# Mixture-of-experts layer in a fused transformer: the gated bias as one single-pass product over gate rows loaded twice

## The chip, the core and the metric

The kernel runs on one core of a Trainium2 chip. The metric is the device time of one execution in microseconds; lower is better. Engines in the profile's rows: PE is TensorE's matmuls, PEld its weight loads, DVE VectorE, ACT ScalarE, POOL GpSimd, SP SyncE (SPq its DMA issues).

## What is computed

Tokens are made from 128 images and texts (96 tokens of 64 channels each), then come a convolution, a mixture of eight experts, an attention and a second mixture. The change concerns the first mixture, for each normalised token row:

```python
logits = tokens @ router_w.T
probs = softmax(logits)
rw, re = top_k(probs, 2)
rw = rw / rw.sum(-1)
combine = zeros((N, E)).at[arange(N)[:, None], re].set(rw)
out = tokens
for e in range(8):
    h = gelu(tokens @ w1[e] + b1[e])
    y = h @ w2[e] + b2[e]
    out = out + combine[:, e:e + 1] * y
```

The part `combine[:, e] * b2[e]`, summed over experts, is the gated bias: a product of the gates (8 rows, one for each expert) with the 8x64 matrix `b2`.

## The kernel before

The program is a sequence of stages with a barrier between them: `tokens` (to 88 us in the profile), `route` (normalisation, logits and choice of experts, to 170 us), `experts` (its last product at 335 us), `attention`, `last_layer`. Each engine has its own instruction list and the engines meet at semaphores.

`experts` works on 32 groups (`NG`) of four images, 384 token columns each (`GT`). Channels lie on the partitions; the activations `xs` hold a rounded high part and a rest, 64 rows each. In a body for group g, TensorE runs for each of four chunks c (two experts each, 128 hidden rows) `up` (two single-pass products of 384 columns with `up_high` and `up_low`, into `ex_up`) and `spread` (one product that copies the gates of two experts over 128 rows, into `ex_gate`). Ahead of the third chunk it runs `residual` for group g - 1, which starts the accumulation in `ex_down`; behind the four chunks come `turn_back` (group g - 2), `down` (group g - 1) and `turn` (group g - 4). ScalarE takes the gelu of each chunk (`hidden`, semaphore `activated`), copies `ex_down` to `expert_sum` and the turned rows to `ln_turned`; VectorE multiplies `hidden` by the gates (`gated`) and does the next normalisation; GpSimd has its reciprocal root. `ex_up` has two buffers, so the third `up` waits until the first gelu of the group has ended.

Two halves of a group (even and odd images of a pair, `of_half`, 192 columns each, `GH`) go to the two halves of the rows of `ex_down`. A tile of type fp32r holds values rounded to the precision of one pass; a product of such tiles is single-pass. In float32 a product is full-precision and shows as two recorded pieces. The gates come in rounded parts too: rows 0 to 7 of `gate_stage` are the high parts, rows 8 to 15 the rests, rows above are zero. SyncE loads them two groups ahead, in a ring of four buffers, and stores `xn` and `xt` for the attention.

The bodies run from -2 to 34; those of 6 to 29 are a loop that steps by four, with the addresses of DRAM and of `h` and `xs` worked out in registers; the others are unrolled. In body 3 TensorE and VectorE also finish the choice of experts for the last quarter of the tokens (`choice_turn`, `choice_low`), whose earlier steps VectorE does in bodies 0 to 2.

Of the kernel before, what the change touches and what calls it, by code (L numbers as in the profile page):

```python
# [6 lines left out]
F32 = mybir.dt.float32  # L7
# [10 lines left out]
D = 64  # L18
NMAP = 7
NE = 8  # L20
# [6 lines left out]
WEIGHT_LOADS = 19  # L27
# [129 lines left out]
def tokens(nc, sb, pb, sem, A, P):  # L157
# [12 lines left out]
    with ExitStack() as tmp:  # L170
# [56 lines left out]
        for s in range(2):  # L227
# [10 lines left out]
                    (P["up_bias"][:, :], A["L0_ffn_b1"].rearrange("(k two) f -> (two f) k", two=2)),  # L238
                    (P["down_bias"][0:NE, :], A["L0_ffn_b2"]), (P["down_bias"][NE:2 * NE, :], A["L0_ffn_b2"])]
        assert len(weights) == WEIGHT_LOADS  # L240

        with nc.Block() as block:
# [27 lines left out]
            def _(pool):  # L270
# [8 lines left out]
                nc.gpsimd.memset(P["down_bias"][:, :], 0.0).then_inc(bias_cleared, 1)  # L279
# [338 lines left out]
def route(nc, sb, pb, sem, A, P):  # L618
# [10 lines left out]
    with ExitStack() as tmp:  # L629
# [27 lines left out]
        sel_cleared = sem("sel_cleared")  # L657
        hb = halves(P["h"][:, :], B)
        loaded = P["weights_loaded"]

        with nc.Block() as block:
# [96 lines left out]
            def _(pool):  # L758
                nc.gpsimd.memset(C.half[:, :], 0.5).then_inc(C.half_set, 1)
                for t in range(NRG):  # L760
# [15 lines left out]
                    if t == 4:  # L776
                        pool.wait_ge(sel_cleared, 1)
                        nc.gpsimd.tensor_copy(P["sel"][0:2 * NE, :], P["sel_raw"][:, :])
# [131 lines left out]
def experts(nc, sb, pb, sem, A, P):  # L910
# [4 lines left out]
    with ExitStack() as tmp:  # L915
# [33 lines left out]
        loads_of = lambda g, r: (g - r) * (32 // RING) + 32  # L949
# [6 lines left out]
        with nc.Block() as block:  # L956
            @block.sync
            def _(sp):
                def load(g, r, edge):
                    if at_least(edge, -2, RING):  # L960
                        sp.wait_ge(downed, g - (RING - 1))
                    for i in range(2):
                        sp.dma_start(gate[r][i * NE:(i + 1) * NE, :].bitcast(F32),
                                     P["gates"][i, bass.ds(g, 1)].rearrange("o e b t -> (o e) (b t)")
                                     ).then_inc(gate_loaded[r], 16)
# [34 lines left out]
            def _(pe):  # L1000
# [17 lines left out]
                def residual(g, edge):  # L1018
                    if at_least(edge, 1, 1):
                        pe.wait_ge(copied, g)  # L1020
                    x = P["xs"][:, bass.ds(g * GT, GT)]
                    nc.tensor.matmul(ps_down[:, 0:GH], P["stack_ident"][:, :], of_half(x, 1), start=True, stop=False,
                                     skip_group_check=True)
                    nc.tensor.matmul(ps_down[0:D, 0:GH], P["stack_ident"][:, D:2 * D], of_half(x, 0), start=False,
                                     stop=False, skip_group_check=True)

                def down(g, r, edge):
                    for s in range(2):
                        nc.tensor.matmul(ps_down[side(s), 0:GH], P["down_bias"][:, :],
                                         of_half(gate[r][:, :].bitcast(F32), s), start=False, stop=False,  # L1030
                                         skip_group_check=True)
                    for c in range(CH):
                        pe.wait_ge(gated_ready, g * CH + (c + 1))
                        for s in range(2):
                            last = nc.tensor.matmul(ps_down[side(s), 0:GH], P["down"][:, c * D:(c + 1) * D],
                                                    of_half(cols(gated[r % 2], c), s), start=False, stop=(c == CH - 1),
                                                    skip_group_check=True)
                    last.then_inc(downed, 1)
# [25 lines left out]
                def body(g, r, edge):  # L1064
                    q = r % 2
                    for c in range(CH):
# [3 lines left out]
                        if c == CH // 2 and within(edge, 1):  # L1070
                            residual(g - 1, edge)
# [734 lines left out]
def program(nc, A):  # L1806
# [4 lines left out]
    with ExitStack() as ctx:  # L1811
# [3 lines left out]
        def sem(name):  # L1815
# [6 lines left out]
            down=sb("down", [128, CH * D]), up_bias=sb("up_bias", [128, CH]), down_bias=sb("down_bias", [128, D]),  # L1822
# [18 lines left out]
        for name, shape in (("wq_raw", [128, D * HEADS]), ("wk_raw", [128, D * HEADS]), ("wv_raw", [128, D * HEADS]),  # L1841
                            ("wo_raw", [D, HEADS * D]), ("up_raw", [128, NE * D]), ("sel_raw", [2 * NE, CH * 128]),
                            ("stack_raw", [128, 2 * D]), ("centre", [128, 128])):
# [86 lines left out]
```

## Time and profile before

| | |
|---|---|
| three runs | 874.22, 874.47, 876.54 us (median 874.47) |
| the profiled execution | 871.14 us, its span 869.3 us |
| TensorE / VectorE / ScalarE busy | 90% / 67% / 54% of the span |
| mean granted TensorE clock | 0.934 |

The span runs from the first to the last instruction; the profiled execution's own time is 1.8 us longer. Busy time of TensorE counts overlapping pieces once, and the ends of its matmuls are modelled, so distances between starts are the safer reading. The granted clock is given as a share of 2.4 GHz.

### The profile page before, as it was taken

To read this page: it belongs to the slowest core of one execution; us is meant where nothing else is said; L and a number is where in the kernel's file an instruction comes from. 1 tells how busy PE (TensorE), PEld (TensorE's weight loads), DVE (VectorE), ACT (ScalarE), POOL (GpSimd) and SP (SyncE) were. 2 spreads that over 40 slices of the span, in tenths; PEclk is the share of its full clock that TensorE was granted. 3 is DMA by queue.
4 is the path that set the end of the run, shared out by engine and by line. 5 is a ranking of instruction groups with operands and counts; after the bars stand their busy time and mean duration, and the time that the engine had idled before them with its cause. 6 is when DMAs were issued, how large, how long until landed. Compare 5 with 4: busy or idle time off the path is not lost. (4 is left out here: it accounts for less than half of the span.)

```text
span 869.3 us, 19958 instructions
## 1 busy us (share of the span) xinstructions
PE 782.9 (90%) x5634; PEld 576.2 (66%) x5634; DVE 580.9 (67%) x1454; ACT 468.8 (54%) x1096; POOL 220.9 (25%) x342
## 2 busy tenths in 40 slices
PE   6989545699999992999999999999979999999996
PEld 3769445578888881445454454454438999999996
DVE  1886677288888882355555555555555888888886
ACT  4871444266666661555555655555545555565553
POOL 3451744102222223411111111111121223232232
PEclk9999655599999996899999999999997999999999
DMA  9910233301211124222122222222110111111111
GB/s 178 204 20 2 56 91 88 87 21 42 47 46 46 45 49 95 64 60 78 54 68 68 54 72 64 54 72 63 46 32 11 31 34 27 36 27 36 27 27 36
DMA packets 109183, 49.14 MB, mean 57 GB/s; under 512 B 92855, under 2 KB 108299, under 8 KB 109148
## 3 DMA queue, kind: packets, MB, share of 16 engines
q1 hardware_dynamic: 108548, 48.61, 24.1%
q8 instruction: 18, 0.29, 0.1%
q14 instruction: 17, 0.14, 0.1%
q10 hardware_dynamic: 312, 0.08, 0.1%
q0 software_dynamic: 288, 0.02, 0.0%
HBM read 29.01 MB, written 13.37 MB: 49 GB/s over the span
## 5 line engine op out<-in xcount | busy, mean ns | idle before, releaser
L1372 ACT ACTIVATE attn<-at_scores 96x768 f32<-96x768 f32 x128 | 96.4, 802 | 38.1 <-PE at_scores L1296 38.1
L104 POOL TENSOR_TENSOR ln_variance<-ln_power,norm_consts 96x4 f32<-96x4 f32 x64 | 16.1, 252 | 370.8 <-DVE ln_power L98 370.8
L1410 DVE COPY xm<-at_xm 128x384 f32<-128x384 f32 x64 | 35.7, 557 | 105.9 <-PE at_xm L1282 105.9
L1296 PE MATMUL at_scores<-xm,x_scored 64*96 64x384 f32 x512 | 99.6, 508 | 3.4 <-issue 2.7
L1303 PE MATMUL at_ax<-attn,x_tokens 96*64 96x384 f32 x512 | 95.3, 493 | 0.0
L1414 DVE COPY attn_x<-at_ax 128x384 f32<-128x384 f32 x128 | 70.7, 555 | 34.6 <-PE at_ax L1303 31.2
L1130 DVE TENSOR_TENSOR gated<-hidden,ex_gate 128x384 f32<-128x384 f32 x128 | 68.8, 550 | 26.9 <-ACT hidden L1093 15.1
L1611 PE MATMUL la_y<-down_low,hidden_high 128*128 128x256 f32 (+1 forms) x384 | 83.2, 298 | 0.0
L1611 PE MATMUL la_y<-down_high,hidden_high 128*128 128x256 f32 (+1 forms) x384 | 78.3, 286 | 0.4 <-DVE chosen_output L1752 0.4
L1611 PE MATMUL la_y<-down_high,hidden_low 128*128 128x256 f32 (+1 forms) x384 | 77.9, 285 | 0.0
L1093 ACT ACTIVATE hidden<-ex_up,up_bias 128x384 f32<-128x384 f32 x128 | 69.1, 578 | 6.3 <-PE ex_up L1007 4.4
L1752 DVE TENSOR_REDUCE chosen_output<-la_y 128x64 f32<-128x512 f32 x96 | 66.2, 690 | 6.7 <-PE la_y L1630 2.3
L1296 PEld LDWEIGHTS at_scores<-xm,x_scored 64*96 64x96 f32 x512 | 38.1, 161 | 49.0 <-issue 44.6
L107 POOL TENSOR_TENSOR ln_rstd<-ln_variance,norm_consts 96x4 f32<-96x4 f32 x64 | 64.2, 1003 | 5.0
L1282 PE MATMUL at_xm<-x_projected,score 64*128 64x384 f32 x256 | 54.4, 502 | 11.3 <-DMA x_projected<-xt_dram 10.6
L1611 PEld LDWEIGHTS la_y<-down_high,hidden_high 128*128 128x128 f32 x384 | 62.3, 191 | 0.6 <-issue 0.6
L1303 PEld LDWEIGHTS at_ax<-attn,x_tokens 96*64 96x64 f32 x512 | 31.0, 136 | 44.6 <-ACT attn L1372 17.7
L1679 ACT ACTIVATE marks<-logits_now,largest_logit 128x8 fp32r<-128x8 f32 x96 | 28.9, 301 | 58.2 <-DVE largest_logit L1741 58.2
L1611 PEld LDWEIGHTS la_y<-down_high,hidden_low 128*128 128x128 f32 x384 | 60.0, 190 | 0.0
L1611 PEld LDWEIGHTS la_y<-down_low,hidden_high 128*128 128x128 f32 x384 | 59.4, 192 | 0.0
L1569 POOL TENSOR_TENSOR logits_less_max<-logits_now,largest_logit 128x24 f32<-128x24 f32 x32 | 14.8, 463 | 137.0 <-DVE marks L1744 137.0
L1330 PE MATMUL at_ax<-attn_x,value 128*64 128x192 f32 x512 | 48.7, 332 | 1.0 <-DVE attn_x L1414 1.0
(187 smaller groups left out, 1731.0 us busy)
## 6 DMA issues: line engine op xcount, KB each, us to landing
x_projected<-xt_dram SPq DMA_DIRECT2D x64, 96.0 KB, 2.4
x_scored<-xt_dram SPq DMA_DIRECT2D x64, 96.0 KB, 2.4
image<-in_x SPq DMA_DIRECT2D x8, 441.0 KB
xs<-ln_high SPq DMA_DIRECT2D x32, 96.0 KB, 2.3
xs<-ln_low SPq DMA_DIRECT2D x32, 96.0 KB, 2.3
xn_dram<-ln_out SPq DMA_DIRECT2D x32, 96.0 KB, 1.7
xt_dram<-ln_turned SPq DMA_DIRECT2D x64, 48.0 KB, 2.0
x_tokens<-xn_dram SPq DMA_DIRECT2D x32, 96.0 KB, 2.1
```

Source lines behind the costliest of these rows:

```text
L107: nc.gpsimd.tensor_tensor(L.rstd[q][:, :], L.variance[q][:, :], consts[0][:, 0:L.nb], ALU.pow).then_inc(L.rstd_ready, 1)
L1093: nc.scalar.activation(cols(hidden, c), ps_up[c % 2][:, 0:GT], ACT.Gelu, bias=P["up_bias"][:, c:c + 1]).then_inc(activated, 1)
L1130: nc.vector.tensor_tensor(cols(gated[q], c), cols(hidden, c), ps_gate[c][:, 0:GT], ALU.mult).then_inc(gated_ready, 1)
L1282: last = nc.tensor.matmul(ps_m[:, bank(s)], P["score"][side(s), k * 128:(k + 1) * 128], xp[q][side(s), :], start=True, stop=True)
L1296: last = nc.tensor.matmul(ps_s[b % 2][0:T, bank(s)], x[q][side(s), b * T:(b + 1) * T], mv, start=True, stop=True)
L1303: last = nc.tensor.matmul(ps_x[BANK_OF[b]][side(s), 0:CH * T], xt[q][:, b * D:(b + 1) * D], attn[b][:, s * CH * T:(s + 1) * CH * T], start ...
L1330: last = nc.tensor.matmul(ps_x[0][side(s), 0:GT // 2], P["value"][:, k * D:(k + 1) * D], rhs, start=(k == 0), stop=(k == CH - 1))
L1372: nc.scalar.activation(attn[b][:, :].rearrange("p (s n) -> p s n", s=2), ps_s[b % 2][0:T, :].rearrange("p (s n) -> p s n", s=2)[:, :, 0:CH ...
L1410: nc.vector.tensor_copy(m[q][:, k * GT:(k + 1) * GT], ps_m[:, bank(0)]).then_inc(even_copied, 1)
L1414: nc.vector.tensor_copy(ax[q][:, b * CH * T:(b + 1) * CH * T], ps_x[BANK_OF[b]][:, 0:CH * T]).then_inc(kept, 1)
L1611: last = nc.tensor.matmul(ps_y[t][:, 2 * a:2 * a + b - a], h[q][:, tokens], w[:, c * WIDE + a:c * WIDE + b], start=(i == 0), stop=False, s ...
L1752: nc.vector.tensor_reduce(halves(y[q][:, t * D:(t + 1) * D], 2), ps_y[t][:, :].rearrange("p (s n) -> p s n", s=2)[:, :, 0:256].rearrange(" ...
```

## The change

The bias `b2` is loaded into a float32 tile `bias_raw` in the right half of its columns, four times (twice 8 rows at row 0, twice at row 32), the rest is zero. In `route`, GpSimd rounds the whole tile to `down_bias` (now 128 columns, fp32r) behind the seventh group's normalisation, and behind the ninth's replaces rows 32 to 63 by what the rounding left out. SyncE loads the gates of a group twice, at rows 0 to 15 and 32 to 47 of `gate_stage`, with four DMAs in place of two. So one single-pass product has gates (high and rest) times bias (rounded) and gates times the bias's rest. The two full-precision products in `down` go, and two single-pass ones come into `residual`: one with 128 weight columns for the second half of the group (the left 64 are zero), one with 64 for the first.

```diff
-WEIGHT_LOADS = 19
+WEIGHT_LOADS = 21
+GATE_COPY = 32
...
-                    (P["down_bias"][0:NE, :], A["L0_ffn_b2"]), (P["down_bias"][NE:2 * NE, :], A["L0_ffn_b2"])]
+        weights += [(P["bias_raw"][at + i * NE:at + (i + 1) * NE, D:2 * D], A["L0_ffn_b2"]) for at in (0, GATE_COPY) for i in range(2)]
...
-                nc.gpsimd.memset(P["down_bias"][:, :], 0.0).then_inc(bias_cleared, 1)
+                nc.gpsimd.memset(P["bias_raw"][:, :], 0.0).then_inc(bias_cleared, 1)
...
+                    if t == 6:
+                        pool.wait_ge(sel_cleared, 2)
+                        pool.wait_ge(rstd_ready, t + 1)
+                        nc.gpsimd.tensor_copy(P["down_bias"][:, :], P["bias_raw"][:, :]).then_inc(bias_rounded, 1)
+                    if t == 8:
+                        pool.wait_ge(bias_rounded, 1)
+                        pool.wait_ge(rstd_ready, t + 1)
+                        low = P["down_bias"][GATE_COPY:2 * GATE_COPY, :]
+                        nc.gpsimd.tensor_tensor(low, P["bias_raw"][GATE_COPY:2 * GATE_COPY, :], low.bitcast(F32),
+                                                ALU.subtract).then_inc(bias_rounded, 1)
+                        pool.wait_ge(bias_rounded, 2)
...
-        loads_of = lambda g, r: (g - r) * (32 // RING) + 32
+        loads_of = lambda g, r: (g - r) * (64 // RING) + 64
...
-                    for i in range(2):
-                        sp.dma_start(gate[r][i * NE:(i + 1) * NE, :].bitcast(F32),
-                                     P["gates"][i, bass.ds(g, 1)].rearrange("o e b t -> (o e) (b t)")
-                                     ).then_inc(gate_loaded[r], 16)
+                    for at in (0, GATE_COPY):
+                        for i in range(2):
+                            sp.dma_start(gate[r][at + i * NE:at + (i + 1) * NE, :].bitcast(F32),
+                                         P["gates"][i, bass.ds(g, 1)].rearrange("o e b t -> (o e) (b t)")
+                                         ).then_inc(gate_loaded[r], 16)
...
+                    nc.tensor.matmul(ps_down[:, 0:GH], P["down_bias"][:, :], of_half(gate[r][:, :], 1), start=False,
+                                     stop=False, skip_group_check=True)
                     nc.tensor.matmul(ps_down[0:D, 0:GH], P["stack_ident"][:, D:2 * D], of_half(x, 0), start=False,
                                      stop=False, skip_group_check=True)
+                    nc.tensor.matmul(ps_down[0:D, 0:GH], P["down_bias"][:, D:2 * D], of_half(gate[r][:, :], 0),
+                                     start=False, stop=False, skip_group_check=True)
 
                 def down(g, r, edge):
-                    for s in range(2):
-                        nc.tensor.matmul(ps_down[side(s), 0:GH], P["down_bias"][:, :],
-                                         of_half(gate[r][:, :].bitcast(F32), s), start=False, stop=False,
-                                         skip_group_check=True)
```

TensorE, a body of the experts' stage before, from the second chunk's `spread` to `turn` (`stack_ident` is the residual, `expert_sum` is `turn_back`, `gated` is `down`, `ln_out` is `turn`; one instruction of full precision shows as two pieces in the trace):

```order
L1015 MATMUL ex_gate<-gate_stage,sel 128x384
L1022 MATMUL ex_down<-xs,stack_ident 128x192
L1024 MATMUL ex_down<-xs,stack_ident 64x192
L1005 MATMUL ex_up<-xs,up_high 128x384
...
L1049 MATMUL ex_misc<-ident,expert_sum 96x128 x2
L1029 MATMUL ex_down<-gate_stage,down_bias 64x192 x2
L1035 MATMUL ex_down<-gated,down 64x192 x8
L1060 MATMUL ex_misc<-ident,ln_out 128x96 x2
```

and the same stretch of the changed kernel:

```order
L1029 MATMUL ex_gate<-gate_stage,sel 128x384
L1036 MATMUL ex_down<-xs,stack_ident 128x192
L1038 MATMUL ex_down<-gate_stage,down_bias 128x192
L1040 MATMUL ex_down<-xs,stack_ident 64x192
L1042 MATMUL ex_down<-gate_stage,down_bias 64x192
L1019 MATMUL ex_up<-xs,up_high 128x384
...
L1063 MATMUL ex_misc<-ident,expert_sum 96x128 x2
L1049 MATMUL ex_down<-gated,down 64x192 x8
L1074 MATMUL ex_misc<-ident,ln_out 128x96 x2
```

The bias has moved from the head of `down`, behind the third and fourth chunks, to between and behind the residual's two products, ahead of the third chunk.

SyncE's issues at the start of the stage and in the first unrolled bodies, before:

```order
L963 DMA gate_stage<-gates_dram 8x384 x12
L614 DMA gates_dram<-choice_gates_high 128x96 x2
L614 DMA gates_dram<-choice_gates_low 128x96 x2
L963 DMA gate_stage<-gates_dram 8x384 x2
L981 DMA xn_dram<-ln_out 96x256
```

and in the changed kernel:

```order
L977 DMA gate_stage<-gates_dram 8x384 x24
L615 DMA gates_dram<-choice_gates_high 128x96 x2
L615 DMA gates_dram<-choice_gates_low 128x96 x2
L977 DMA gate_stage<-gates_dram 8x384 x4
L995 DMA xn_dram<-ln_out 96x256
```

Each group's two loads have become four of the same size, ahead of the stores of `xn` and `xt` of that body.

## Rows read from the trace of the kernel before

**Rows 1.** Stretch, length, busy PE, PEld, DVE, ACT, POOL (counts), granted clock, DMA share, GB/s.
```profile
200.00:315.00 115.00, 115.00 (x918) 96.03 (x916) 94.44 (x218) 73.69 (x169) 28.76 (x48) 1.00 0.20 47
```

**Rows 2.** Waits, 200 to 315 us: who for whom, total, times, longest (us).
```profile
PEld ex_down L1029 <- issue: 4.4, 24, 0.2
...
PEld ex_up L1005 <- ACT hidden L1093: 0.2, 1, 0.2
```

**Rows 3.** TensorE in order of time: start, length, name, count.
```profile
225.48 0.39 PE L1060 MATMUL ex_misc<-ident,ln_out 96*128 96x96 f32 x2
...
228.49 0.55 PE L1029 MATMUL ex_down<-gate_stage,down_bias 128*64 128x192 f32 x4
228.86 1.47 PE L1035 MATMUL ex_down<-gated,down 128*64 128x192 f32 x16
230.26 0.39 PE L1060 MATMUL ex_misc<-ident,ln_out 96*128 96x96 f32 x2
```

**Rows 4.** The same group in order of time, gelu and weight loads.
```profile
226.37 0.58 ACT L1093 ACTIVATE hidden<-ex_up,up_bias 128x384 f32<-128x384 f32 x1
...
226.80 0.14 PEld L1024 LDWEIGHTS ex_down<-xs,stack_ident 128*64 128x64 f32 x1
...
227.01 0.19 PEld L1005 LDWEIGHTS ex_up<-xs,up_high 128*128 128x128 f32 x1
...
227.12 0.19 PEld L1007 LDWEIGHTS ex_up<-xs,up_low 128*128 128x128 f32 x1
```

**Rows 5.** Weight loads at the head of a turn of the loop.
```profile
221.94 0.13 PEld L1024 LDWEIGHTS ex_down<-xs,stack_ident 128*64 128x64 f32 x1
222.23 0.19 PEld L1005 LDWEIGHTS ex_up<-xs,up_high 128*128 128x128 f32 x1 [0.15 <-ACT hidden L1093]
222.34 0.19 PEld L1007 LDWEIGHTS ex_up<-xs,up_low 128*128 128x128 f32 x1
```

**Rows 6.** Weight loads around group 0's residual.
```profile
177.52 0.13 PEld L1024 LDWEIGHTS ex_down<-xs,stack_ident 128*64 128x64 f32 x1
...
177.60 0.19 PEld L1005 LDWEIGHTS ex_up<-xs,up_high 128*128 128x128 f32 x1
...
177.71 0.19 PEld L1007 LDWEIGHTS ex_up<-xs,up_low 128*128 128x128 f32 x1
```

**Rows 7.** Busy time while the last choice is made; columns as in rows 1.
```profile
176.80:188.10 11.30, 9.73 (x74) 7.86 (x73) 10.73 (x25) 6.77 (x16) 0.00 (x0) 1.00 0.02 4
```

**Rows 8.** The start of the experts' stage, in order of time.
```profile
172.15 2.69 SPq L963 DMA_DIRECT2D gate_stage<-gates_dram  x8
...
174.03 0.26 PEld L1015 LDWEIGHTS ex_gate<-gate_stage,sel 128*128 128x128 f32 x1 [0.46 <-DMA gate_stage<-gates_dram]
```

**Rows 9.** SyncE's issues in the loop, in order of time.
```profile
226.48 1.41 SPq L986 DMA_DIRECT2D xt_dram<-ln_turned  x2
228.15 0.75 SPq L963 DMA_DIRECT2D gate_stage<-gates_dram  x2
229.16 0.34 SPq L981 DMA_DIRECT2D xn_dram<-ln_out  x1
231.17 1.40 SPq L986 DMA_DIRECT2D xt_dram<-ln_turned  x2
```

**Rows 10.** Groups of GpSimd instructions: busy us, mean ns, idle before.
```profile
L1453 POOL TENSOR_TENSOR up_low<-up_raw,up_high 128x256 fp32r<-128x256 f32 x1 | 0.7, 722 | 0.1
L775 POOL CAST stack_ident<-stack_raw 128x128 fp32r<-128x128 f32 x1 | 0.5, 452 | 0.0
```

**Rows 11.** GpSimd behind the seventh and the ninth rstd of `route`.
```profile
112.44 0.20 POOL L763 TENSOR_TENSOR ln_mean_square<-ln_mean_square,norm_consts 96x8 f32<-96x8 f32 x1 [3.32 <-DVE ln_mean_square L672]
...
120.94 0.20 POOL L763 TENSOR_TENSOR ln_mean_square<-ln_mean_square,norm_consts 96x8 f32<-96x8 f32 x1 [0.87 <-DVE ln_mean_square L672]
```

**Rows 12.** Last weights issued (durations in ns, first and last start).
```profile
L267 SPq DMA_DIRECT2D down_bias<-in_L_ffn_b x2: 297/352/408, 44.4 to 44.8; - x2
```

**Rows 13.** Their first reader, TensorE, same columns.
```profile
L337 PE MATMUL tok_ps<-ident,wq_raw x8: 421/421/426, 60.6 to 62.1; 128*64 128x128 f32 x8
```

More of the change, by code:

```diff
@@ L237, in tokens @@
                      A["L0_ffn_w2"].rearrange("(k two) f c -> (two f) k c", two=2)),
-                    (P["up_bias"][:, :], A["L0_ffn_b1"].rearrange("(k two) f -> (two f) k", two=2)),
-                    (P["down_bias"][0:NE, :], A["L0_ffn_b2"]), (P["down_bias"][NE:2 * NE, :], A["L0_ffn_b2"])]
+                    (P["up_bias"][:, :], A["L0_ffn_b1"].rearrange("(k two) f -> (two f) k", two=2))]
+        weights += [(P["bias_raw"][at + i * NE:at + (i + 1) * NE, D:2 * D], A["L0_ffn_b2"]) for at in (0, GATE_COPY) for i in range(2)]
         assert len(weights) == WEIGHT_LOADS
@@ L657, in route @@
         sel_cleared = sem("sel_cleared")
+        bias_rounded = sem("bias_rounded")
         hb = halves(P["h"][:, :], B)
@@ L777, in _ @@
                         pool.wait_ge(sel_cleared, 1)
-                        nc.gpsimd.tensor_copy(P["sel"][0:2 * NE, :], P["sel_raw"][:, :])
+                        nc.gpsimd.tensor_copy(P["sel"][0:2 * NE, :], P["sel_raw"][:, :]).then_inc(sel_cleared, 1)
+                    if t == 6:
[9 more added lines that the diff above has]
+                        pool.wait_ge(bias_rounded, 2)
             @block.sync
@@ L1016, in spread, with residual @@
                                      start=True, stop=True).then_inc(gate_spread, 1)
-                def residual(g, edge):
+                def residual(g, r, edge):
                     if at_least(edge, 1, 1):
@@ L1070, in body @@
                         if c == CH // 2 and within(edge, 1):
-                            residual(g - 1, edge)
+                            residual(g - 1, (r - 1) % RING, edge)
                         if within(edge, 0):
@@ L1821, in program @@
             router=sb("router", [128, 2 * NE]), stack_ident=sb("stack_ident", [128, 2 * D], F32R),
-            down=sb("down", [128, CH * D]), up_bias=sb("up_bias", [128, CH]), down_bias=sb("down_bias", [128, D]),
+            down=sb("down", [128, CH * D]), up_bias=sb("up_bias", [128, CH]), down_bias=sb("down_bias", [128, 2 * D], F32R),
             sel=sb("sel", [128, CH * 128], F32R),
@@ L1842, in program @@
                             ("wo_raw", [D, HEADS * D]), ("up_raw", [128, NE * D]), ("sel_raw", [2 * NE, CH * 128]),
-                            ("stack_raw", [128, 2 * D]), ("centre", [128, 128])):
+                            ("stack_raw", [128, 2 * D]), ("centre", [128, 128]), ("bias_raw", [128, 2 * D])):
             P[name] = sb(name, shape)
```

## The prediction

> **What bounds the kernel now.** I read first the busy time by stretches. In the loop of the experts' stage (200 to 315 us) TensorE is busy all the time, at a granted clock of 1.00, that is 2.4 GHz; VectorE is at 94.4 of 115 us, ScalarE at 73.7 [rows 1]. The waits of the same stretch agree: the weight loads wait for another engine once, 0.2 us; the other entry, 4.4 us in 24 pieces of 0.18 before L1029, is put down to issue [rows 2]. So time taken off TensorE here should shorten the stage, unless another chain lies right beneath it. The order in time gives the length of a group: from one `turn` (L1060, 225.48) to the next (230.26), 4.78 us [rows 3]. 32 groups run in this way, the residuals of 24 (groups 5 to 28) in the loop that steps by four.
>
> A busy TensorE still hides a wait, since a load is recorded when it is let go. In the group at 226.8 us the load for the third `up` (L1005) starts at 227.01, 0.21 behind the one before it (L1024, 226.80). The group's first gelu runs 0.58 us from 226.37, to 226.95: the load waits for `activated`, and goes 0.05 us behind it [rows 4]. In the group at 221.9, the first of a turn of the loop, the wait is long enough to be named: 0.15 us for ScalarE [rows 5]. Where nothing is waited for, the L1024 load at 177.52 is followed by L1005 at 177.60 and L1007 at 177.71 [rows 6]. So the change puts its new products exactly where TensorE has a little time to spare, and the question is how much.
>
> **The change part by part.** *Removed from `down`.* Four recorded pieces of L1029 stand ahead of sixteen of L1035. The first starts at 228.49, L1035 at 228.86 [rows 3]: 0.37 us. Part of that is the start of such a chain, as are the 0.18 us of idle before it [rows 2]; L1035 will pay both once it comes first. The sixteen pieces of L1035 take 1.47 us, they start in pairs (the two halves at once), and the last piece lasts 0.33, so a pair costs (1.47 - 0.33)/7 = 0.163 us. L1029 is two pairs: **0.326 us a group** saved, 0.37 at most.
>
> *Added to `residual`.* Two single-pass products of 192 columns, one with 128 weights and one with 64. No row has them, but the rows beside them are of the same form. Behind a load of 128 weights the next load starts 0.11 us later (L1005 to L1007, 227.01 to 227.12 and 177.60 to 177.71), behind the 64-weight L1024 with its 192 columns 0.08 to 0.09 us (177.52 to 177.60) [rows 4, 6]. I lay the new chain from the place of the L1024 load: bias of 128 weights, +0.11 L1024, +0.09 bias of 64, +0.09 L1005, +0.11 L1007, in all 0.40 us from that place to the L1007 load. Before, the same distance is 0.32 (226.80 to 227.12), at the head of a turn of the loop 0.40 (221.94 to 222.34), and 0.19 without a wait (177.52 to 177.71) [rows 4 to 6]. So the cost is 0.08, 0.00 or 0.21 us, since the wait for the gelu is swallowed: L1005's load would be due at 226.80 + 0.29 = 227.09, behind the 227.01 at which it is let go now. Bounds of the unknown: nothing beyond the wait (0.00) from below; from above the full recorded length of both loads, as if none overlapped, 0.19 + 0.14 [rows 4], less the 0.12 of the wait, 0.21. I take the distances between starts, as they are what the engine keeps up in these rows.
>
> The Trainium skill, "TensorE: Matmul & The Clock Gate", section "LDWEIGHTS (loading the stationary operand)", has a load last its number of columns over 1.2 GHz, 107 ns for 128 and 53 for 64, whatever the rows used. The trace agrees on the 128 (0.11 us); by that page the 64-weight pair would be bound by its 192 columns, 0.08 us each, the chain would be 0.38 us and the sum 0.4 us better.
>
> *Sum over groups.* Loop, 18 groups: 0.326 - 0.08 = 0.245 each, 4.4 us. Loop, the 6 at the head of a turn: 0.326, 2.0 us. Groups 3, 4, 29, 30 and 31 outside it, taken as without a wait: 0.326 - 0.21, together 0.6 us. Groups 0 to 2: VectorE chooses the last quarter's experts then and is busy 10.7 of the 11.3 us from 176.8 to 188.1 [rows 7]; TensorE waits for it, so groups 0 and 1 gain nothing, and of group 2 only `down`, behind that wait, counts: 0.3 us. Together **7.3 us**.
>
> *The loads of the gates.* SyncE issues four for a group in place of two. At the start of the stage they stand on the path: TensorE's first `spread` waits 0.46 us for the second of them at 174.03, and the eight issues from 172.15 take 2.69 us, 0.34 each [rows 8]. It will wait for the fourth: two issues more, **0.7 us lost**. Everything behind is late by as much, since the first gating on VectorE and the second `up` follow it, and VectorE is full until 188 [rows 7]. In the loop two loads and what follows them take 229.16 - 228.15 = 1.01 us, so SyncE gets 1.0 us more a group. It is free from 229.16 + 0.34 = 229.50 to 231.17, 1.67 us [rows 9]; less 1.01, less the 0.24 by which a group is shorter, 0.4 us stay. Queued behind the extra loads are the stores of `xn` and `xt`, read only in the next stage; their buffers are asked for two groups later. The loads themselves run two groups ahead. Cost nothing; if the cover were gone, a group would last as long as SyncE needs for it.
>
> *Rounding the bias on GpSimd.* A cast of 128x128 takes 0.45 us, and the subtraction lies below the 0.72 us of one of 128x256 [rows 10]. The cast follows the seventh rstd, where GpSimd idles 3.32 us before 112.44; the subtraction follows the ninth, with 0.87 us idle before 120.94 [rows 11]. Both are hidden; without cover they would cost 1.2 us. The two weight loads more and the larger memset lie in the first stage. The last weight is issued at 44.8 us and the first reader of the weights starts at 60.6 [rows 12, 13]: nothing, and 0.8 us if that cover were gone.
>
> *Other chains beneath.* ScalarE's chain (down, expert_sum, turned copy, gelu, L1005) gives 4.78 - 0.33 = 4.45 us a group, TensorE now 4.53: TensorE leads by 0.08. VectorE is idle for 115 - 94.4 = 20.6 us in those 24 groups [rows 1], 0.86 each, of which 0.24 go. So the full gain should arrive, but little more could.
>
> The sum is 7.3 - 0.7 = 6.6 us. The durations are from an execution of 871.14 us (span 869.3), which would come to 864.5; the three runs' median is 874.47, 3.3 above it, and I carry the difference over: **867.9 us**.
>
> **The rivals.**
> *The new products cost their upper bound*, 0.21 us beyond the wait in the loop and 0.33 outside: gain 24 x 0.11 + 0.3 - 0.7 = 2.2 us, 872.3. For it speaks only that weight loads are recorded 0.19 us long; against it that they follow one another in 0.08 to 0.11 [rows 6]. Chance 0.10.
> *Another engine's chain caps the group.* If the gelu chain or VectorE's runs 0.1 us longer when packed, the loop gives 0.15 us a group, 3.6 + 0.9 - 0.7 = 3.8 us: 870.7. That ScalarE's chain lies 0.08 us beneath TensorE's speaks for it, VectorE's 18% of idle time against [rows 1]. Chance 0.13.
> *The saving doesn't reach the stage* (the restart behind the transposes grows to fill the place of L1029): only the cost of the products and the 0.7 us stay, 0.08 x 18 + 0.21 x 5 + 0.7 = 3.2 us, 877.7. L1035's own distance of 0.163 us a pair leaves no room in it for the bias, so little speaks for it. Chance 0.02.
> *SyncE becomes the bound, slower.* A group on it costs 4.78 - 1.67 = 3.11 us now. It decides from 4.78 us on, if each of the two new loads takes 0.83 us instead of 0.50; if all four took the 0.82 us of the slower kind here (the `xt` stores: 228.15 - 226.48 for two [rows 9]), SyncE would need 3.11 - 1.01 + 3.3 = 5.4 us, and the loop would be 24 x 0.6 = 14 us longer, 889. Against it: the loads are eight rows each, and the new ones are of the same form as the two that take 0.50. Chance 0.03.
> *The clock.* The mean granted clock of the execution is 0.934 and that of the loop 1.00 [rows 1], so (1 - 0.934) x 869 / 0.5 = 115 us of other stages run at 1.2 GHz. If the ends of those stretches fall 3 us later or earlier for the shifted start of the stages behind, work of TensorE there takes up to 1.5 us more or less. It is in every case's range.
>
> **How the numbers follow.** The forecast has 0.72, with 866.0 to 870.0 as its own range (products free: -1.4 us; clock and spread of runs: 1.5). The range of 8 in 10 takes in the capped cases: 865.3 to 871.7. A measurement of this kernel tells 0.3%, 2.6 us. Faster by over that: the forecast, the capped cases and part of the upper bound, 0.86; within: 0.09; slower: 0.05.
>
> **What would show it.** In the profile after: no pieces of the bias in `down`, L1035's successor starting where L1029 did; two new products of some 0.09 to 0.11 us between the residual's; a group of 4.53 us in the loop (4.45 if free); no wait of the third `up` for a gelu; the first `spread` at about 174.7 instead of 174.0 measured from the same stage start; SyncE's free time down from 1.67 to about 0.4 us a group; the stages before 170 us unchanged. Wrong would be: a loop period over 4.6 us, waits of TensorE for VectorE or for the gates in the loop, or GpSimd late at the ninth rstd.

## The result, and the profile after

| | before | changed |
|---|---|---|
| four runs each on one chip, median | 874.35 us (873.7 to 876.54) | 865.71 us (865.17 to 866.65) |
| the profiled execution | 871.14 us, span 869.3 | 866.65 us, span 864.8 |
| mean granted TensorE clock in it | 0.934 | 0.932 |

The ratio is 0.9905, 95% interval 0.988 to 0.993: 8.6 us faster by these medians. Two later comparisons gave 0.994 [0.9918, 0.9961] and 0.9932 [0.9908, 0.9956], 6.7 and 5.8 us. Why the three differ is part of what follows.

The page of the changed kernel (before: TensorE 782.9 us busy in 5634 instructions, VectorE 580.9):

```profile
span 864.8 us, 19949 instructions
PE 776.7 (90%) x5570; PEld 574.0 (66%) x5570; DVE 579.6 (67%) x1454; ACT 470.9 (54%) x1096; POOL 222.0 (26%) x344
```

TensorE in order of time, from one `turn` (the first line) through the second chunk of a group to the next (start, length; answers to [rows 3]):

```profile
224.47 0.39 PE L1074 MATMUL ex_misc<-ident,ln_out 96*128 96x96 f32 x2
...
225.61 0.34 PE L1029 MATMUL ex_gate<-gate_stage,sel 128*128 128x384 f32 x1
225.78 0.25 PE L1036 MATMUL ex_down<-xs,stack_ident 128*128 x1
225.87 0.28 PE L1038 MATMUL ex_down<-gate_stage,down_bias 128*128 128x192 f32 x1
225.98 0.25 PE L1040 MATMUL ex_down<-xs,stack_ident 128*64 x1
226.07 0.25 PE L1042 MATMUL ex_down<-gate_stage,down_bias 128*64 128x192 f32 x1
226.16 0.36 PE L1019 MATMUL ex_up<-xs,up_high 128*128 x1
...
227.24 0.38 PE L1063 MATMUL ex_misc<-ident,expert_sum 128*96 128x128 f32 x2
227.55 1.52 PE L1049 MATMUL ex_down<-gated,down 128*64 128x192 f32 x16
229.00 0.39 PE L1074 MATMUL ex_misc<-ident,ln_out 96*128 96x96 f32 x2
```

The bias's four pieces at the head of `down` are gone: from `turn_back` to `down` it is now 227.55 - 227.24 = 0.31 us, and `down` is recorded from 227.55 to `turn` at 229.00. A group, from one `turn` to the next (224.47 and 229.00), lasts 4.53 us.

The weight loads of the same stretch, and ScalarE beside them (answer to [rows 4]):

```profile
225.79 0.19 PEld L1038 LDWEIGHTS ex_down<-gate_stage,down_bias 128*128 128x128 f32 x1
225.90 0.14 PEld L1040 LDWEIGHTS ex_down<-xs,stack_ident 128*64 128x64 f32 x1
225.99 0.14 PEld L1042 LDWEIGHTS ex_down<-gate_stage,down_bias 128*64 128x64 f32 x1
226.08 0.19 PEld L1019 LDWEIGHTS ex_up<-xs,up_high 128*128 128x128 f32 x1
226.19 0.19 PEld L1021 LDWEIGHTS ex_up<-xs,up_low 128*128 128x128 f32 x1
```
```profile
225.36 1.11 ACT L1107 ACTIVATE hidden<-ex_up,up_bias 128x384 f32<-128x384 f32 x2
```

The first gelu ends before 226.0 (0.58 us from 225.36); the third `up` is loaded at 226.08, at its own turn behind the load before it, and no longer on the gelu's word.

The waits from 200 to 312 us (answer to [rows 2]), and the busy times of the stretch (answer to [rows 1]):

```profile
ACT expert_sum L1129 <- PE ex_down L1049: 31.2, 25, 1.3
DVE gated L1144 <- PE ex_gate L1029: 8.7, 25, 0.4
PEld ex_down L1049 <- issue: 4.5, 25, 0.2
```
```profile
200.00:312.00 112.00, 112.00 (x892) 96.42 (x891) 96.19 (x223) 76.27 (x174) 30.10 (x50) 1.00 0.23 55
```

TensorE still has no idle time (112.00 us busy of 112.00), at a clock of 1.00; `issue` has moved from the bias to `down`'s first product, as the prediction had it. VectorE and ScalarE wait for TensorE.

SyncE in one group, and its waits in the stretch before and after (answers to [rows 9]):

```profile
227.15 1.55 SPq L977 DMA_DIRECT2D gate_stage<-gates_dram  x4
...
229.91 1.42 SPq L1000 DMA_DIRECT2D xt_dram<-ln_turned  x2
```
```profile
SPq L986 <- ACT ln_turned L1120: 35.4, 23, 2.1
```
```profile
SPq L1000 <- ACT ln_turned L1134: 11.8, 22, 1.3
```

The four loads of the gates take 1.55 us. SyncE's wait for the turned rows has gone from 1.54 to 0.54 us a group (35.4/23 and 11.8/22).

GpSimd's rounding in `route` (answer to [rows 11]):

```profile
108.97 0.29 POOL L784 CAST down_bias<-bias_raw 128x128 fp32r<-128x128 f32 x1
112.15 0.20 POOL L765 TENSOR_TENSOR ln_mean_square<-ln_mean_square,norm_consts 96x8 f32<-96x8 f32 x1 [2.90 <-DVE ln_mean_square L674]
...
119.93 0.45 POOL L789 TENSOR_TENSOR down_bias<-bias_raw,down_bias 32x128 fp32r<-32x128 f32 x1
120.72 0.20 POOL L765 TENSOR_TENSOR ln_mean_square<-ln_mean_square,norm_consts 96x8 f32<-96x8 f32 x1 [0.34 <-DVE ln_mean_square L674]
```

GpSimd goes on waiting for VectorE behind both: hidden. The start of the stage, SyncE, TensorE and GpSimd (answers to [rows 8]):

```profile
171.06 5.41 SPq L977 DMA_DIRECT2D gate_stage<-gates_dram  x16
```
```profile
173.77 0.69 PE L1029 MATMUL ex_gate<-gate_stage,sel 128*128 128x384 f32 x1 [1.12 <-DMA gate_stage<-gates_dram]
```
```profile
169.54 1.50 POOL L1187 MEMSET gate_stage<- 128x384 f32 x4 [16.18 <-POOLq L663]
```

I measure the start from the first clearing of `gate_stage`, which opens the stage in every kernel. The first `spread` stands 4.23 us behind it (173.77 - 169.54) and stood 3.41 behind it before (the clearing began at 170.62): 0.8 us later.

**Where the time went.** Further points of the two profiled executions, all read as distances between starts:

| distance | before | changed | |
|---|---|---|---|
| transposes of the last choice to the last `turn` | 147.06 | 140.25 | -6.8 |
| of these, groups 5 to 28 (first `residual` of group 5 to that of group 29) | 114.8 | 108.9 | -5.9 |
| first clearing to those transposes | 17.52 | 19.42 | +1.9 |
| the `attention` stage | 307.9 | 309.0 | +1.1 |
| all else | | | -0.7 |
| span | 869.3 | 864.8 | -4.5 |

The part that the change was made in gives 6.8 us. Two positive rows took 3.0 us of it back in this execution, of which the prediction names only 0.7, the loads at the start. The rest is the clock. TensorE's half clock lasted until 176.9 us here, 7.4 us into the stage, and until 174.2 before, 3.6 into it; at the seam to `attention` it lasted 23.9 us against 20.5.

The other profiled executions bear this out. Of the eight whose first `spread` stands 4.07 to 4.23 us behind the first clearing, four have the half clock end 2.9 to 3.7 us into the stage and the transposes of the last choice 18.1 to 18.2 us into it; four have it end at 7.4 to 9.0 us and the transposes at 19.3 to 19.4. So of the 1.9 us some 0.7 are the loads' and 1.2 the clock's. In `attention`, from its first product to the first of the last layer, 307.4 us pass where the half clock ends 7.9 us behind that first product, 307.9 where it ends 8.9 behind it, 308.3 at 9.7 and 309.0 at 10.8.

**A wait in the last layer.** The row "all else" hides two parts: the stages ahead were 1.1 us shorter here, the last layer 0.4 longer. In the last layer of the changed kernel VectorE once waits 1.61 us for a store of the result, and TensorE then stands idle for 1.0 us:

```profile
698.50 0.69 DVE L1766 TENSOR_REDUCE chosen_output<-la_y 128x64 f32<-128x512 f32 x1 [1.61 <-DMA out<-chosen_output]
```

That store lands 3.4 us behind its issue; the slowest of the kernel before takes 2.3. The same wait, 1.3 to 1.9 us, stands at the same place in all eight profiled executions of the changed kernel and of those variants of it that keep each product once. It is absent from the kernel before, from the loads alone and from the products issued twice, and without the products 0.4 us are left, in two pieces. Where the half clock ends 7.7 to 8.5 us into the last layer, the layer lasts, from its first product to the end, 216.1 to 217.2 us with the wait and 214.7 to 215.3 without it, so it costs about 1.5 us. The prediction has no term for it. What makes the store late is not shown, nor that the change does: two kernels with the same loads and roundings lack it, or nearly.

### The profile page after: what moved, and what is told of

Read it like the earlier page. It is cut to its first block and busy times, and to the rows that moved or that the text cites. A ratio compares the mean times of both kernels' runs of the same rounds, so it can differ in the third digit from the quotient of the medians.

```text
span 864.8 us, 19949 instructions
## 1 busy us (share of the span) xinstructions
PE 776.7 (90%) x5570; PEld 574.0 (66%) x5570; DVE 579.6 (67%) x1454; ACT 470.9 (54%) x1096; POOL 222.0 (26%) x344
## 5 line engine op out<-in xcount | busy, mean ns | idle before, releaser
L1144 DVE TENSOR_TENSOR gated<-hidden,ex_gate 128x384 f32<-128x384 f32 x128 | 68.7, 550 | 23.2 <-PE ex_gate L1029 19.4
```

Source lines behind the costliest of these rows:

```text
L1144: nc.vector.tensor_tensor(cols(gated[q], c), cols(hidden, c), ps_gate[c][:, 0:GT], ALU.mult).then_inc(gated_ready, 1)
```

## The experiments

Every kernel was compared with the kernel before on the same chip. "Loop" is the distance between the first `residual` products of two neighbouring groups in the loop (before 4.767 us, at the head of a turn of the loop 4.83; changed 4.533 throughout, with one of 4.62). "Start" is the distance from the first clearing to the first `spread`.

**The loads alone**: the kernel before, with the gates loaded twice.

```diff
-        loads_of = lambda g, r: (g - r) * (32 // RING) + 32
+        loads_of = lambda g, r: (g - r) * (64 // RING) + 64
...
+                    for at in (0, 32):
```

> The kernel before, with the gates of each group loaded twice (four DMAs) as in the changed one; rows 32 to 47 meet zero rows of the weights, so what is computed is the same. Theory: the loads cost nothing in the loop (a group stays at 4.77 to 4.78 us) and 0.8 us at the first spread, which starts 4.2 us behind the first clearing of gate_stage in place of 3.4; where TensorE idles before it, its clock also rises later, 1 us more. Total against before +0.8 to +1.9 us. Rival: SyncE or the queue slows the loop, a group of over 4.80 us and +3 us or more.

Measured: 873.84 us (10 runs) against 872.63 (21 runs), ratio 1.0003 [0.9984, 1.0022]. Loop 4.767 and 4.833, exactly as before; start 4.09, 0.68 more than before. The second loads are free in the loop and cost 0.7 us at the start. The rival, a slower loop, is refuted.

**The products taken away**: the changed kernel without the two products; the bias is missing from its result.

```diff
-                    nc.tensor.matmul(ps_down[:, 0:GH], P["down_bias"][:, :], of_half(gate[r][:, :], 1), start=False,
...
-                    nc.tensor.matmul(ps_down[0:D, 0:GH], P["down_bias"][:, D:2 * D], of_half(gate[r][:, :], 0),
```

> The changed kernel without the two bias products (the experts' bias is left out of the result), all loads and roundings kept. Theory, two chains: the gelu chain was 4.77 - 0.33 = 4.44 us a group, and it ends up first again, so a group goes from 4.53 to 4.44 and the two products, 0.20 us of starts, are worth only 0.09 us each group, 2.2 us over the loop, about 863.5 us. Rival: TensorE is the only bound and a group goes to 4.53 - 0.20 = 4.33 us, 861 us.

Measured: 862.8 us (4 runs), ratio 0.9881 [0.9848, 0.9914]. Loop 4.45, at the head of a turn 4.49. By TensorE's own work it would be 4.533 - 0.20 = 4.33. Its weight loads in a group of the loop, and the gelus:

```profile
211.23 0.13 PEld L1038 LDWEIGHTS ex_down<-xs,stack_ident 128*64 128x64 f32 x1
211.44 0.19 PEld L1019 LDWEIGHTS ex_up<-xs,up_high 128*128 128x128 f32 x1
```
```profile
210.81 1.11 ACT L1103 ACTIVATE hidden<-ex_up,up_bias 128x384 f32<-128x384 f32 x2
```

The third `up` goes 0.21 behind the 64-weight load, as in the kernel before, and 0.12 more than the 0.09 at which it follows where nothing is waited for [rows 6]; the gelu (0.58 us from 210.81) ends at 211.39, so that load again starts 0.05 behind it. The wait for the gelu binds here, and 4.45 is the ScalarE chain that the prediction put beneath. The two products cost 0.08 us a group, not 0.20, because 0.12 of them lie in that wait. Groups outside the loop wait less for the gelu (0.13 between the same two loads in the group at 202.4) and last 4.36 to 4.38 us without the products, 4.53 with them.

**The products issued twice**: two more of the same form (the bias is added twice).

```diff
+                    nc.tensor.matmul(ps_down[:, 0:GH], P["down_bias"][:, :], of_half(gate[r][:, :], 1), start=False,
...
+                    nc.tensor.matmul(ps_down[0:D, 0:GH], P["down_bias"][:, D:2 * D], of_half(gate[r][:, :], 0),
```

> The changed kernel with each of the two bias products issued twice in the residual (the bias counts double in the result). Theory: no wait is left to hide in, so the pair costs its starts in full, 0.11 + 0.09 = 0.20 us a group: 4.73 us in the loop, +6 us over all, 872 us. Rival: small products cost their recorded weight loads (0.19 + 0.14 = 0.33 us): 4.86 us, 876 us.

Measured: 870.83 us (10 runs), ratio 0.9988 [0.9964, 1.0011]. Loop 4.733, 0.200 more than 4.533. The loads:

```profile
226.64 0.19 PEld L1038 LDWEIGHTS ex_down<-gate_stage,down_bias 128*128 128x128 f32 x1
226.75 0.19 PEld L1040 LDWEIGHTS ex_down<-gate_stage,down_bias 128*128 128x128 f32 x1
226.86 0.14 PEld L1042 LDWEIGHTS ex_down<-xs,stack_ident 128*64 128x64 f32 x1
226.95 0.13 PEld L1044 LDWEIGHTS ex_down<-gate_stage,down_bias 128*64 128x64 f32 x1
227.04 0.13 PEld L1046 LDWEIGHTS ex_down<-gate_stage,down_bias 128*64 128x64 f32 x1
```

Uncovered, the pair costs 0.11 + 0.09 us, as the distances between its loads have it. The Trainium skill, "TensorE: Matmul & The Clock Gate", section "LDWEIGHTS (loading the stationary operand)", has a load last its number of columns over 1.2 GHz, for 128 columns an estimate of 107 ns, and these rows agree with 0.11. By that page's figures the 64-column one would, as an estimate, be bound by its 192 streamed columns at 0.08, and the rows show 0.09.

In the stage, from the last choice's transposes to the last `turn`, this kernel takes 146.0 us against the changed kernel's 140.4 in an execution of the same mean clock (0.934), 5.6 more. The whole spans of these two differ by 4.1 only (868.0 and 863.9): the last layer, where the changed kernel has the wait and this one lacks it, is 2.1 us shorter here.

**The bias in its old place**: the two single-pass products at the head of `down`.

```diff
                 def down(g, r, edge):
+                    nc.tensor.matmul(ps_down[:, 0:GH], P["down_bias"][:, :], of_half(gate[r][:, :], 1), start=False,
+                                     stop=False, skip_group_check=True)
+                    nc.tensor.matmul(ps_down[0:D, 0:GH], P["down_bias"][:, D:2 * D], of_half(gate[r][:, :], 0),
+                                     start=False, stop=False, skip_group_check=True)
```

> The changed kernel with the two new single-pass products at the head of down, where the full-precision ones were, in place of in the residual. Theory: the wait of the third up for the gelu comes back (0.12 us), and the pair costs its 0.20 us in full: a group is 4.77 - 0.33 + 0.20 = 4.64 us in place of 4.53, +2.6 us over the changed kernel. Rival: only the count of passes matters and the place does not, 4.53 us.

Measured: 870.67 us (10 runs), ratio 0.9972 [0.9958, 0.9987]. Loop 4.62, at the head of a turn 4.68.

```profile
225.39 0.13 PEld L1038 LDWEIGHTS ex_down<-xs,stack_ident 128*64 128x64 f32 x1
225.68 0.19 PEld L1019 LDWEIGHTS ex_up<-xs,up_high 128*128 128x128 f32 x1 [0.15 <-ACT hidden L1107]
...
226.95 0.19 PEld L1042 LDWEIGHTS ex_down<-gate_stage,down_bias 128*128 128x128 f32 x1
227.06 0.14 PEld L1044 LDWEIGHTS ex_down<-gate_stage,down_bias 128*64 128x64 f32 x1
227.33 1.17 PEld L1049 LDWEIGHTS ex_down<-gated,down 128*64 128x64 f32 x16
```

This is the head of a turn of the loop, where the wait for the gelu is long enough to be named (0.15 us); in the other groups the third `up` stands 0.21 behind the 64-weight load again (220.77 to 220.98), as in the kernel before. The wait is back, and the products come on top of it. So of the 0.234 us that the change gains in a group of the loop, 0.15 comes from the cheaper products (4.767 - 4.62) and 0.09 from their place (4.62 - 4.533). The rival, that the place doesn't matter, is refuted.

**A longer warm-up ahead of the stage**, against the late rise of the clock.

```diff
-        WARM_UP = 6
+        WARM_UP = 9
```

> The changed kernel with 9 in place of 6 throw-away products of 512 columns at the start of the experts' stage, so that TensorE has 1.28 us more to do while the first gates are on their way (it idled 1.12 us before the first spread). Theory: the 1.1 us that the start lost beyond the 0.8 of the loads is TensorE's clock, which rose to 2.4 GHz at 176.9 us, 7.4 us behind the stage's start, in place of 3.6; kept busy it rises before or soon behind the first spread, and the last choice's transposes come at 18.3 us behind the stage's start in place of 19.4: -1 us, 864.7 us. Rival: the delay is of the loads alone and nothing moves, or the longer warm-up delays the first spread (+0.2 us).

Measured: 867.53 us (6 runs), ratio 0.9947 [0.9924, 0.997]. Start 4.66: the warm-up now ends after the gates have landed. The half clock lasted until 174.7 us, 5.4 us into the stage, and a new stretch of it came in the first groups, behind one in which TensorE was busy for 1.45 of 3.40 us (start:end, length; then busy time of TensorE, its loads, VectorE, ScalarE, GpSimd with counts, granted clock, DMA share, GB/s):

```profile
185.00:188.40 3.40, 1.45 (x11) 1.16 (x9) 3.26 (x8) 1.44 (x3) 0.00 (x0) 1.00 0.07 14
188.40:191.80 3.40, 3.40 (x16) 2.92 (x16) 2.29 (x6) 1.84 (x4) 0.00 (x0) 0.50 0.24 61
```

The expected 864.7 us did not come, and the last choice's transposes stood 18.9 us into the stage, not 18.3. With no gap left the clock still rose later than in the next run, where TensorE waits 0.75 us for the gates and its clock rises 3.7 us into the stage. The theory that a gap in the warm-up alone holds the clock down is not confirmed. TensorE waits for VectorE's choice there in every kernel; it is in some executions only that the clock falls behind that wait.

**The changed kernel again**, for its difference and its clock.

> The changed kernel as it is, for more executions beside the kernel before. In the last call 21 executions of the kernel before lay between 870.05 and 875.98 us, and fell by 0.42 us for each 0.001 of mean granted clock. Theory: the change is worth the 6 to 6.6 us that its loop and start show (24 groups 0.25 us shorter, start 0.7 us longer), and the 8.6 us between the first medians is the placing of the stretches at 1.2 GHz in few executions: the difference of medians comes out at 6 to 7 us, ratio 0.992 to 0.993. Rival: 8.6 us holds with many executions, ratio 0.990, and something outside the loop gains 2 us.

Measured: 866.24 us (6 runs) against 872.9 (19 runs), ratio 0.994 [0.9918, 0.9961]. The rival, 8.6 us again, is refuted. Its profiled execution, with a clock of 0.934, has span 863.9, start 4.12 and the half clock of the start ending at 173.7: from the first clearing to the last `turn` 158.6 us, against 164.6 before. That is -6.0, where the first profiled execution had -4.9.

**Earlier first loads**: the first load of each buffer waits only for the clearing of its own buffer.

```diff
+                    else:
+                        sp.wait_ge(gate_cleared, g + 1)
...
-                        sp.wait_ge(gate_cleared, RING)
```

> The changed kernel, but the first loads of each of the four gate buffers wait only for the clearing of their own buffer instead of all four. The first load leaves 1.1 us earlier. Theory: the start is bound by the fourth load of group 0 (first spread 4.2 us behind the start of the clearing); it goes to 3.1 us, where TensorE's own warm-up and first up end, so 1.1 us come back, 1 us less than the changed kernel over all. Rival: the choice of the last quarter's experts or the store of the gates binds the start and nothing moves.

Measured: 866.97 us (6 runs), ratio 0.9936 [0.9917, 0.9955]. Start 3.38, so the 0.7 us are back, not the 1.1 expected; the loop stays. The span of its profiled execution, 868.5 us, holds a half-clock stretch of 3.4 us at 192.5, in a group that lasts 5.9 us.

**The same kernel and the changed one, side by side.**

> The same kernel as e6_clear_each, to be laid beside the changed kernel on one chip. Theory: the loop keeps 4.53 us a group, the first spread comes 3.4 us behind the first memset of gate_stage and the time, read at an equal mean granted clock, lies 0.7 us below the changed kernel's. Rival: what the start wins is lost at the next barrier (the distance from the last choice's transposes to the last turn grows by as much), and the two are equal.

> The changed kernel once more, for the comparison with e9_clear_each_again. Theory: first spread 4.1 us behind the first memset of gate_stage, loop 4.53 us, and 6 to 7 us below the kernel before. If it were 8 us or more again, the clock's placement would not explain the difference between the first comparison and the second.

Measured: 867.06 and 866.78 us (6 runs each) against 872.55 (11 runs); ratios 0.9936 [0.9911, 0.9961] and 0.9932 [0.9908, 0.9956]. Starts 3.25 and 4.09. The first clearing and the first `spread` of the first of them:

```profile
171.50 1.49 POOL L1188 MEMSET gate_stage<- 128x384 f32 x4 [17.40 <-POOLq L663]
```
```profile
174.75 0.45 PE L1030 MATMUL ex_gate<-gate_stage,sel 128*128 128x384 f32 x1
```

The medians don't tell the two apart; what the trace shows at the start is 0.8 us. It isn't lost again within the stage: from the last choice's transposes to the last `turn` the two take 139.6 and 139.5 us. That rival is refuted for the stage, and no gain over the whole execution is shown. Both executions have a loop of 4.520 us where the same kernels had 4.533 on other occasions; the longer warm-up and the one load for both parts have 4.520 too.

The profiled execution of the changed kernel is a long one here, span 869.1 at a clock of 0.925, and shows where: `tokens`, to which the change only adds two weight loads and a larger clearing, ran at half clock for 10 us, and the first product of `route` came 3.6 us later than in the first profiled execution of the same kernel (91.54 against 87.95). The last product of `tokens` starts at 90.1 to 90.3 us in all four profiled executions with such a stretch of 10.2 us, at 89.0 in the one with 6.8 us, and at 86.5 to 86.9 in the seven without, the kernel before among them.

```profile
62.80:69.60 6.80, 6.38 (x59) 6.12 (x59) 4.64 (x4) 3.80 (x7) 3.62 (x3) 1.00 0.01 4
69.60:79.80 10.20, 9.80 (x56) 9.41 (x57) 4.10 (x5) 0.87 (x2) 2.12 (x2) 0.50 0.00 0
79.80:92.00 12.20, 11.15 (x99) 10.76 (x98) 9.35 (x14) 0.49 (x1) 0.10 (x1) 1.00 0.01 1
```

**One load for both parts**: as the earlier first loads, and the high parts and the rests in one DMA of 16 rows.

```diff
-                        for i in range(2):
-                            sp.dma_start(gate[r][at + i * NE:at + (i + 1) * NE, :].bitcast(F32),
+                        sp.dma_start(gate[r][at:at + 2 * NE, :].bitcast(F32),
+                                     P["gates"][0:2, bass.ds(g, 1)].rearrange("i o e b t -> i (o e) (b t)")
```

> As the kernel that clears each buffer on its own, and high parts and rests of the gates in one DMA each (16 rows), so two DMAs a group in place of four. Theory: SyncE's time costs nothing in the loop, which stays at 4.53 us; its wait for the turned copy goes from 0.5 back to 1.5 us a group; the first spread is bound by TensorE's own work already, at 3.1 us. The time is that of the kernel that clears each buffer on its own within 0.5 us. Rival: the queue's load is felt in the loop or by the first groups, and 1 us or more is gained.

Measured: 867.69 us (6 runs), ratio 0.9952 [0.9935, 0.9968]. The loop stays, at 4.520 us. Start 4.07: not the 3.1 expected, and 0.7 to 0.8 more than with the earlier first loads of eight rows.

```profile
170.22 5.35 SPq L978 DMA_DIRECT2D gate_stage<-gates_dram  x8
```

Eight issues of 16 rows take 5.35 us, as long as the sixteen of 8 rows take in the changed kernel (5.41): 0.67 us for 16 rows (24 KB) and 0.34 for 8 (12 KB). In the loop two of 16 rows take 1.52 us and four of 8 rows 1.55, so SyncE's wait for the turned rows stays at 0.45 us a group and doesn't go back to the 1.5 expected. For these loads the time goes with what they carry and not with the number of DMAs. It is no rule by rows or bytes for every DMA: the store of `xn`, 96 rows and 96 KB, takes 0.35. The first `spread` waits 0.49 us for the second load, issued at 171.02, and goes 2.8 us behind that issue; in the changed kernel it goes 1.7 us behind the issue of the fourth load (172.11). So the larger loads land later behind their issue.

**What the runs say together.** For 125 executions of nine kernels the mean granted clock is on record (the first four of the kernel before are not among them). I fitted one slope of the time against it, with a level for each kernel: -0.46 ± 0.06 us for each +0.001, with 1.1 us left over as scatter. The clocks lie between 0.921 and 0.936. At a clock of 0.930 the kernels stand as follows (level from the fit, ± 95%):

| kernel | runs | us |
|---|---|---|
| before | 51 | 873.0 ± 0.3 |
| loads twice | 10 | 873.6 ± 0.7 |
| changed | 16 | 867.2 ± 0.5 |
| changed, earlier first loads | 12 | 866.4 ± 0.6 |
| the same, one load for both parts | 6 | 866.6 ± 0.9 |
| changed, longer warm-up | 6 | 866.4 ± 0.9 |
| without the products | 4 | 863.7 ± 1.0 |
| products twice | 10 | 871.5 ± 0.7 |
| bias in `down` | 10 | 869.5 ± 0.7 |

The change is worth 5.8 ± 0.6 us at an equal clock. The loads alone cost 0.6 ± 0.7, the earlier first loads give back 0.9 ± 0.8: both agree with the 0.7 of the trace. The old place of the bias costs 2.2 ± 0.9, and 24 groups longer by 0.087 are 2.1. The doubled products cost 4.2 ± 0.8 where the stage shows 5.6; of the 1.4 missing, the last layer's wait, absent there, can account for all. The first comparison's 865.71 is the changed kernel's level at its clocks of 0.932 to 0.934 (867.2 - 3 x 0.46 = 865.8). For its 874.35 of the kernel before no clocks are on record; on the slope it would be a clock of 0.927. That the clock made 2.8 of the 8.6 us is thus likely, and not shown.

## Why the prediction was right, and where it was not

The forecast of 867.9 us lies 2.2 above the first median, 1.5 above the median of all 16 runs of the changed kernel (866.4) and 0.7 above its level at a clock of 0.930. The first median of 865.71 lies in the range of 8 in 10 (865.3 to 871.7) but 0.3 below the forecast's own of 866.0 to 870.0; the two later medians, 866.24 and 866.78, lie in both. Its mechanism held in the loop; its terms one by one:

- *Removed from `down`, 0.326 us.* From `turn_back` to `turn` it was 230.26 - 228.18 = 2.08 us and is 229.00 - 227.24 = 1.76: 0.32. `down`'s first product pays the start of the chain and the 0.18 us of `issue`, as forecast.
- *Added, 0.40 us from the L1024 load's place to the second load of the third `up`.* From 225.79 (bias of 128) to 226.19: 0.40. Above the wait that it swallows it cost 4.533 - (4.767 - 0.32) = 0.09, forecast 0.08. Taking the products away gave 0.08, for a pair in the wait; doubling them gave 0.200, for a pair outside it.
- *The loop, 4.53 us.* Measured 4.533; the chain beneath at 4.45 showed itself once the products were gone. The rivals in which another chain caps the group, the products cost their bound, the saving doesn't reach the stage or SyncE becomes the bound are refuted by the loop's period.
- *At the head of a turn, 0.326 us gained.* Here the step was off: 4.83 became 4.533, 0.30, so six groups gave 1.8 and not 2.0 us. The wait of 0.15 us there didn't hide the products whole: without them such a group takes 4.49 us, so they cost 0.04 and not 0.00. With the 0.234 in place of 0.245 elsewhere and one group of 4.62, the loop gave 5.9 us instead of 6.4.
- *Groups outside the loop.* Groups 3, 4 and 29 went from 4.69 to 4.53, 0.16 each where 0.12 was taken, as some of a wait hides the products there too (0.13 in place of 0.09 between two loads, seen without the products); group 2 from 5.18 to 4.87, 0.32 for 0.3; groups 0 and 1 together from 10.77 to 10.78. All in all 6.8 us for 7.3.
- *The loads.* +0.82, +0.71 and +0.68 us at the start in three profiled executions for 0.7, and +0.68 with the loads alone. In the loop nothing. SyncE's four loads took 1.55 us and not 2.0, and a wait of 0.54 us was left to it for 0.4.
- *GpSimd.* Hidden, with 2.90 and 0.34 us of waiting left behind the two operations.
- *The sum.* 6.8 - 0.7 = 6.1 for the 6.6 forecast; 5.8 ± 0.6 measured. That the two agree doesn't mean that nothing else moved. In two profiled executions of the same mean clock (0.934) the changed kernel's span is 5.4 us shorter: 6.0 from the first clearing to the last `turn`, 0.6 ahead of it and 0.4 in `attention`, less 1.6 in the last layer, where its wait for the store stands. The prediction put the stages behind at nothing but the clock. That was wrong by this wait, which other small differences cover in part: luck, and not foresight.
- *The offset of 3.3 us carried over.* This step failed as the prediction put it. It was the distance of one execution from a median of three. By 51 runs the kernel before has a median of 872.8, so its profiled execution was 1.7 us below, not 3.3. It made the forecast 1.7 us too long: 872.8 - 6.6 would have been 866.2, and the median of the changed kernel's 16 runs is 866.4.
- *The clock, ± 1.5 us.* Too narrow. Executions of one kernel lie from 869.6 to 876.2 us, with the clock between 0.923 and 0.936. In the profiled pair it took 2.3 of the 6.8 us away (3.0 less the loads' 0.7), and the first medians may owe 2.8 of their 8.6 us to it.

What stays open: where the clock falls in one execution and not in another. A longer warm-up didn't settle it. The Trainium skill, "TensorE: Matmul & The Clock Gate", section "What's actually happening", says that the number of matmuls run at the lower level differs from run to run of the same kernel; the two executions of the changed kernel whose `route` begins on TensorE at 87.95 and 91.54 us agree. Open too are what delays the store in the last layer, and the 0.013 us by which a group of the same kernel is shorter on some occasions (4.520 and 4.533).

## What to carry to other kernels

A wait that a busy engine hides (a weight load let go 0.05 us behind the gelu's end, 0.12 us late) is a place in which short work costs less than its length: the two products cost 0.08 to 0.09 us there and 0.17 at the head of `down` (4.62 against the 4.45 without them). Read such a place from the distances of weight loads, and look at what binds when nothing is put there, since that chain (4.45 us here) is as far as a group of the loop can shrink. Add up a forecast against many runs' median, not one profiled execution's distance to a median of three, and compare at an equal granted clock. Compare the stages that the change doesn't touch as well: a sum that comes out right can hide a loss there.

## What was not expected of the hardware

- A mean granted clock lower by 0.001 goes with 0.46 us in an execution of 870, and runs of one kernel spread over up to 0.013 of it. Single half-clock stretches of 3.4 us stand behind TensorE's wait for the choice (188 to 199 us) in some executions, and lengthen that group to 5.9 us or more, from 4.85.
- SyncE takes 0.34 us to issue a load of 8 rows and 0.67 for one of 16 at the start of the stage; joining two loads into one saves nothing, and the larger loads let the first `spread` go 0.7 to 0.8 us later.
- One store of the result lands 3.2 to 3.7 us behind its issue in eight profiled executions, at the same place in the last layer, where the slowest takes 2.3 to 3.0 in the four others.
- At half clock the start of the stage hides less: the 0.8 us of late gates became 1.9 us at the last choice in the execution whose clock rose 3.8 us later in the stage, and 0.6 in the two in which it rose 3.3 to 3.7 us into it, as before (3.6).
